# Weight folding moved behind row 4's projection, column 0's pairs moved ahead of row 1, and z double-buffered, in a two-layer graph network on one core

## What was changed

The two loads of weights move from behind the first piece of x to behind the 60th block; the projection's weight, needed first, now travels with the first piece of x. The folding matmuls and the bias sums move behind row 4's projection and write another PSUM bank. The staging area moves from `part` to the buffers `mt`. In the plan's list, the pairs (i, 0) stand ahead of row 1's singles and not behind row 1, where they stood; a pair is used as soon as its operands exist. `z`, `z_off` and `zh` have two buffers each, and ScalarE forms z and z_off before tanh's argument is awaited, not after. Three durations of the plan change too. The diff, cut:

```diff
 BANKS = 4
 HOLDS = 5
 SUMS = 3
+WEIGHTS_LOAD, WEIGHTS_ROW = 60, 4
 FIRST = ((15, 16), (12, 15), (8, 12), (0, 8))
 
-US = {"double": 3.46, "single": 1.74, "block": 2.53, "landing": 2.2, "project": 0.6, "turn": 0.65, "gates": 1.55,
+US = {"double": 3.46, "single": 1.74, "block": 2.49, "landing": 2.2, "project": 0.6, "turn": 0.65, "gates": 1.55,
       "back": 0.45, "flush": 0.75, "norm": 3.6, "root": 0.5, "h": 0.8, "turned": 1.5, "reset": 0.5, "argument": 0.95,
-      "update": 0.95, "keep": 0.95, "tanh": 0.5, "state": 0.95, "y3": 0.5, "halves": 1.0, "hop": 0.2, "begin": 9.0}
+      "update": 0.95, "keep": 0.95, "tanh": 0.5, "state": 0.95, "y3": 0.5, "halves": 1.0, "hop": 0.2, "begin": 9.0, "inputs": 8.0}
 NEVER = 1e9
 PRODUCTS = {"A1": (1,), "D1": (1, 2), "B": (2,), "D3": (3, 2), "A3": (3,)}
 
...
         self.slot_free = [0.0] * SLOTS
         self.slot_loads = [0] * SLOTS
         self.slot_last = [None] * SLOTS
-        self.dma = 0.0
+        self.dma = US["inputs"]
         self.gates_free = 0.0
         self.issued = 0
         self.known = {2: {}, 3: {}}
...
                     self.later(at, "act", "halves", arg, US["halves"])
 
             def update(at):
-                self.gates_free = at if product == 3 else NEVER
+                done.append(at)
+                self.gates_free = max(done) if product == 3 and len(done) == 2 else NEVER
                 self.later(at, "dve", "keep", arg, US["keep"])
 
             def tanh(at):
-                self.later(at, "act", "update", arg, US["update"], update)
+                done.append(at)
+                self.gates_free = max(done) if product == 3 and len(done) == 2 else NEVER
                 self.later(at, "act", "tanh", arg, US["tanh"],
                            lambda at: self.later(at, "dve", "state", arg, US["state"] + 0.45 * (product == 3), state))
 
+            done = []
             self.gates_free = NEVER
-            self.later(after, "act", "reset", arg, US["reset"],
+            self.later(after - 0.3, "act", "update", arg, US["update"], update)
+            self.later(after - 0.5, "act", "reset", arg, US["reset"],
                        lambda at: self.later(at, "dve", "argument", arg, US["argument"], tanh))
 
     def close(self):
...
     def run(self):
         todo = []
         for r in range(NB):
-            todo += [("A1", r, k) for k in range(NB - 1, r - 1, -1)] + [("D1", r, r - 1)] * (r > 0)
-            todo += [("B", r, r)] + [("D1", i, r - 1) for i in range(r + 1, NB) if r]
+            column = [("D1", i, r - 1) for i in range(r + 1, NB) if r]
+            todo += column * (r == 1) + [("A1", r, k) for k in range(NB - 1, r - 1, -1)] + [("D1", r, r - 1)] * (r > 0)
+            todo += [("B", r, r)] + column * (r > 1)
         for r in range(NB - 1, -1, -1):
             todo += [("D3", r, k) for k in range(NB - 1, r, -1)]
             todo += [("A3", i, r + 1 + (r < 2)) for i in range(r + 1 + (r < 2), NB) if r != 1]
...
         @block.sync
         def _(sp):
             for b, (lo, hi) in enumerate(FIRST):
-                sp.dma_start(x1[:, lo:hi, :, :], x[:, lo:hi, :, :]).then_inc(x_in[b], 16)
-                if b == 0:
+                end = hi * KT * C if b else NB * KT * C + C
+                sp.dma_start(x1w[:, lo * KT * C:end], x[:, lo * KT * C:end]).then_inc(x_in[b], 16)
+            for i, load in enumerate(LOADS):
+                if i == WEIGHTS_LOAD:
                     sp.dma_start(staged, staged_in).then_inc(consts_in, 16)
                     sp.dma_start(consts[:, :], consts_in_).then_inc(consts_in, 16)
-            for load in LOADS:
                 row, k = load["block"]
                 slot = load["slot"]
                 if load["after"] is not None:
...
             def update(e):
                 layer = GATES[e][0] - 2
                 act.wait_ge(g_reset, e + 1)
-                if e:
-                    act.wait_ge(g_state, e)
-                nc.scalar.activation(z[:, :], ps_z, ACT.Sigmoid, bias=bias[:, layer, 1:2])
-                nc.scalar.activation(z_off[:, :], ps_z, ACT.Sigmoid, bias=bias[:, layer, 2:3], scale=-1.0).then_inc(g_z, 1)
+                if e >= 2:
+                    act.wait_ge(g_state, e - 1)
+                nc.scalar.activation(z[e % 2][:, :], ps_z, ACT.Sigmoid, bias=bias[:, layer, 1:2])
+                nc.scalar.activation(z_off[e % 2][:, :], ps_z, ACT.Sigmoid, bias=bias[:, layer, 2:3], scale=-1.0).then_inc(g_z, 1)
 
             def tanh(e):
                 act.wait_ge(g_arg, e + 1)
...
                 else:
                     old = part[C:, row, :]
                     dve.wait_ge(g_halves, HALVES[row])
+                if e >= 2:
+                    dve.wait_ge(g_state, e - 1)
                 for s, side in enumerate(SIDES):
-                    last = nc.vector.tensor_tensor(packed(zh[side, :]), packed(z[side, :]), piece(old, s), ALU.mult)
+                    last = nc.vector.tensor_tensor(packed(zh[e % 2][side, :]), packed(z[e % 2][side, :]), piece(old, s), ALU.mult)
                 last.then_inc(g_step, 1)
 
             def state(e):
                 product, row = GATES[e]
                 dve.wait_ge(g_n, e + 1)
-                nc.vector.tensor_tensor(n[e % 2][:, :], n[e % 2][:, :], z_off[:, :], ALU.mult).then_inc(g_step, 1)
+                nc.vector.tensor_tensor(n[e % 2][:, :], n[e % 2][:, :], z_off[e % 2][:, :], ALU.mult).then_inc(g_step, 1)
                 dve.wait_ge(g_step, STEPS_TO["state", e])
                 if e and GATES[e - 1][0] == 2:
                     dve.wait_ge(g_back, FIRST_LAYER[e - 1] + 1)
                     dve.wait_ge(g_halves, HALVES[GATES[e - 1][1]])
-                last = nc.vector.tensor_tensor(h_new[:, :], n[e % 2][:, :], zh[:, :], ALU.add)
+                last = nc.vector.tensor_tensor(h_new[:, :], n[e % 2][:, :], zh[e % 2][:, :], ALU.add)
                 if product == 2:
                     last.then_inc(g_state, 1)
                 else:
...
                     norm(arg)
                 elif stage == "h":
                     h(arg)
+                    if arg == WEIGHTS_ROW:
+                        weights()
                 elif stage == "argument":
                     argument(arg)
                 elif stage == "keep":
...
 
         @block.tensor
         def _(pe):
-            pe.wait_ge(consts_in, 16 * CONSTS)
-            nc.tensor.matmul(ps_f[C:, :G], fold_l[:, 0, :], fold_r[:, 0, :], start=True, stop=True)
-            nc.tensor.matmul(ps_f[:C, :G], fold_l[:, 1, :], fold_r[:, 1, :], start=True, stop=True)\
-                .then_inc(folded, 1)
+            def fold():
+                pe.wait_ge(consts_in, 16 * CONSTS)
+                nc.tensor.matmul(ps_f[C:, :G], fold_l[:, 0, :], fold_r[:, 0, :], start=True, stop=True)
+                nc.tensor.matmul(ps_f[:C, :G], fold_l[:, 1, :], fold_r[:, 1, :], start=True, stop=True)\
+                    .then_inc(folded, 1)
 
             seen = {1: 0, 2: 0, 3: 0}
 
...
                     use(arg)
                 elif stage == "project":
                     project(arg)
+                    if arg == WEIGHTS_ROW:
+                        fold()
                 elif stage == "turn":
                     turn(arg)
                 elif stage == "gates":
```

More of the change, by code:

```diff
@@ L249, in build @@
         part = sb("part", [P, NB, B])
-        x1 = sb("x1", [P, NB, KT, C])
+        x1w = sb("x1w", [P, NB * KT * C + C])
+        x1 = x1w[:, :NB * KT * C].rearrange("p (b k c) -> p b k c", b=NB, k=KT)
         y13 = sb("y13", [P, NB, KT, C])
         y2 = sb("y2", [P, NB, KT, C])
[L256 to L259, removed]
+        consts = sb("consts", [P, P + 2 * G])
+        w0 = [x1w[:C, NB * KT * C:], x1w[C:, NB * KT * C:]]
+        ident = consts[:, :P]
+        wc = [consts[:, P + i * G:P + (i + 1) * G] for i in range(2)]
         bias = sb("bias", [P, 2, 5])
         agg = sb("agg", [P, B // 2])
-        mt = [sb(f"mt{i}", [P, B]) for i in range(SUMS)]
+        mt_all = sb("mt", [P, SUMS, B])
+        mt = [mt_all[:, i, :] for i in range(SUMS)]
         dev = sb("dev", [P, KT, C])
@@ L269, in build @@
         r = sb("r", [P, B // 2])
-        z = sb("z", [P, B // 2])
-        z_off = sb("z_off", [P, B // 2])
-        zh = sb("zh", [P, B // 2])
+        z = [sb(f"z{i}", [P, B // 2]) for i in range(2)]
+        z_off = [sb(f"z_off{i}", [P, B // 2]) for i in range(2)]
+        zh = [sb(f"zh{i}", [P, B // 2]) for i in range(2)]
         n = [sb(f"n{i}", [P, B // 2]) for i in range(2)]
@@ L284, in build @@
         ps_x = ps[:, 2:, :P]
-        ps_f = ps[:, 3, :]
+        ps_f = ps[:, 0, :]
         SIDES = (slice(0, C), slice(C, P))
@@ L314, in spread @@
             return stat(batch, i).unsqueeze(2).to_broadcast([P, (hi - lo) * KT, C])
-        staged = part[:, 10:12, :].rearrange("p a b -> p (a b)")[:, :8 * C + 12]
+        staged = mt_all[:, :, :].rearrange("p a b -> p (a b)")[:, :8 * C + 12]
         fold_l = staged[:C, :2 * C].rearrange("p (l c) -> p l c", l=2)
```

(22 more changed lines are left out.)

## What the kernel has to compute

```python
h = relu(layernorm(x))
x = x + (adj @ h) @ weight                      # product 1
h = relu(layernorm(x))
def ggc(x, adj, W, wih, whh, bih, bhh):
    m = adj @ (x @ W)                           # product 2 (layer 1), product 3 (layer 2)
    gi, gh = m @ wih.T + bih, x @ whh.T + bhh   # split in three: r, z, n
    r, z = sigmoid(i_r + h_r), sigmoid(i_z + h_z)
    n = tanh(i_n + r * h_n)
    return (1 - z) * n + z * x
h1 = relu(ggc(h, adj, W1, ...)); h2 = relu(ggc(h1, adj, W2, ...))
return x + h2
```

## Where the time went without the edit

| | |
|---|---|
| time, median of 3 (range) | 1450.21 us (1449.74 to 1450.26) |
| profiled execution: its time, its span | 1449.14 us, 1447.3 us |
| TensorE busy, VectorE, ScalarE | 1411.5 us (98%), 520.5 (36%), 104.3 (7%) |
| chain that ended last | TensorE 93%, DMA 5%, queue issue 1% |
| block loads | 523 of 1024 KB, 10.3 us from issue to landing |
| weights' loads | 288 KB (constants) and 262 KB (staged) |
| z and z_off on ScalarE | 32 each, mean 470 ns |

### One profiled run, no edit

The page is one execution under the profiler, slowest core; times in us unless marked ns, Lnnn a source line. Parts: engine busy times, 40 slices in busy tenths (PEclk is TensorE's granted clock), DMA queues, the critical chain, the costliest instruction groups (busy, mean ns, idle before and its releaser), DMA issues.

```text
span 1447.3 us, 16422 instructions
## 1 busy us (share of the span) xinstructions
PE 1411.5 (98%) x6884; PEld 477.5 (33%) x6884; DVE 520.5 (36%) x926; ACT 104.3 (7%) x251; POOL 0.2 (0%) x4
## 2 busy tenths in 40 slices
PE   5889999999999999999999999999999999999997
PEld 1223333333333333333333333333333333333332
DVE  6222121221213222333668633431422405011788
ACT  1000000000000000000022111110000101010133
POOL 0000000000000000000000000000000000000000
PEclk9999999999999999999999999999999999999999
DMA  9999999999999999999899999999999999978993
GB/s 379 421 421 421 422 420 422 404 402 373 422 375 371 414 379 371 380 382 344 292 389 422 421 421 421 399 363 399 383 358 422 359 416 362 412 282 313 413 420 130
DMA packets 78554, 554.25 MB, mean 383 GB/s; under 512 B 8721, under 2 KB 10897, under 8 KB 11409
## 3 DMA queue, kind: packets, MB, share of 16 engines
q1 hardware_dynamic: 78480, 553.20, 95.4%
HBM read 551.07 MB, written 2.10 MB: 382 GB/s over the span
## 4 chain that ended last, share of the span: by engine, by line
PE 93%; DMA 5%; SPq 1%; DVE 0%; issue 0%; ACT 0%; DVEq 0%; ACTq 0%
PE acc L694 53%; PE acc L699 35%; DMA raw<-in_blocks 5%; PE ps L745 1%; PE ps L739 1%; PE ps L741 1%; PE ps L721 1%; PE ps L709 1%; PE ps L751 0%; SPq L378 0%; DVE zh L613 0%; SPq L369 0%; DVE n L619 0%; DVE h_new L624 0%; DVE x L631 0%
## 5 line engine op out<-in xcount | busy, mean ns | idle before, releaser
L694 PE MATMUL acc<-raw,y 128*64 128x512 f32 x3584 | 781.5, 593 | 0.6 <-DMA raw<-in_blocks 0.6
L699 PE MATMUL acc<-raw,y 128*64 128x512 f32 x2560 | 573.8, 597 | 21.4 <-DMA raw<-in_blocks 21.4
L694 PEld LDWEIGHTS acc<-raw,y 128*64 128x64 f32 x3584 | 255.1, 137 | 499.0 <-issue 498.1
L699 PEld LDWEIGHTS acc<-raw,y 128*64 128x64 f32 x2560 | 178.6, 137 | 383.4 <-issue 351.2
L530 DVE TENSOR_TENSOR part<-acc,part 64x512 f32<-64x512 f32 x185 | 126.8, 685 | 257.8 <-PE acc L699 244.0
L531 DVE COPY part<-acc 64x512 f32<-64x512 f32 x19 | 13.0, 684 | 335.5 <-PE acc L694 330.6
L539 DVE TENSOR_TENSOR part<-acc,part 64x512 f32<-64x512 f32 x177 | 122.4, 692 | 6.1
L548 DVE TENSOR_TENSOR part<-acc,part 128x512 f32<-128x512 f32 x91 | 62.9, 692 | 171.6 <-PE acc L694 171.4
L405 ACT ACTIVATE st<-st 128x4 f32<-128x4 f32 x16 | 3.3, 205 | 699.6 <-DVE st L582 699.6
L413 ACT COPY mt<-ps 64x256 f32<-64x256 f32 x32 | 11.7, 367 | 355.6 <-PE ps L721 352.2
L420 ACT ACTIVATE r<-ps,bias 128x256 f32<-128x256 f32 x32 | 15.1, 473 | 134.4 <-PE ps L741 134.4
(11 more groups left out here) (63 smaller groups left out, 272.0 us busy)
## 6 DMA issues: line engine op xcount, KB each, us to landing
raw<-in_blocks SPq DMA_DIRECT2D x523, 1024.0 KB, 10.3
out_x<-x SPq DMA_DIRECT2D x16, 128.0 KB, 8.6
x<-in_x SPq DMA_DIRECT2D x1, 1024.0 KB, 9.0
x<-in_x SPq DMA_DIRECT2D x1, 512.0 KB, 6.9
x<-in_x SPq DMA_DIRECT2D x1, 384.0 KB, 5.3
consts<-in_consts SPq DMA_DIRECT2D x1, 288.0 KB, 3.0
part<-in_staged SPq DMA_DIRECT2D x1, 262.0 KB, 2.8
x<-in_x SPq DMA_DIRECT2D x1, 128.0 KB, 2.1
```

The lines of the kernel that those rows point to most:

```text
L694: last = nc.tensor.matmul(bank[side, :], (y13, y2)[half][:, u["k"], kt, :], moving, start=opens and kt == 0, stop=closes and kt == KT - 1)
L699: last = nc.tensor.matmul(bank[side, :], (y13, y2)[half][:, u["k"], kt, :], moving, start=opens and kt < 2, stop=closes and kt >= KT - 2)
```

## Forecast, written ahead of the run

The prediction took TensorE to bound the kernel from the first column of pairs on, and the load queue ahead of that. Its terms, 5.9 - 0.9 + 1.8 + 0.9 = 7.7 us saved, gave 1442.5 us, range 1439.0 to 1446.5.

## Measured

New time over old: 0.9938, so faster.

| kernel | time, median (range) | ratio to before, 95% interval | span of the profiled execution |
|---|---|---|---|
| before | 1450.24 us (1449.74 to 1450.72) | | 1447.3 us |
| changed | 1441.34 us (1440.6 to 1441.37) | 0.9938 [0.9922, 0.9953] | 1439.6 us |

The change saves 8.9 us by the medians and 7.7 us by the two profiled executions; the interval of the ratio allows 6.8 to 11.3 us. The forecast was 7.7 us saved, 1442.5 us, range 1439.0 to 1446.5.

The account below looks back on a forecast made before the run.

Parts of the forecast that it names:

- The start: Rows 1 and 2: column 0's early pairs let 13 us of loads pile up; pair (2,1) begins at 164.0 us, 5.9 us won.
- 1.3 us of queue time: Head of the load queue: 550 KB of weights leave it, worth 1.3 us, already taken off in the 5.9 us.
- The fold: TensorE's busy stream: folding now stands in it, 0.9 us lost.
- The last gates' wait of 3.5 us for z_off: End: two buffers end this wait, but the last flush still comes first, so half is counted, 1.8 us won.
- Another 0.9 us: End: z and z_off, 0.94 us together, leave the stretch between argument and tanh, 0.9 us won.
- The feared outcome: Gates' stretches: gates go before banks are free; three waits cost 10.5 us, giving 1453.0 us; chance of slower 0.04.

## Looking back

### Why the prediction was right, and which of its steps were not

The main cause of the saving is the place of column 0's pairs (blocks used for two products at once, where a single serves one) in the order of work, ahead of row 1's singles: with that part alone put into the kernel before, the time was 1444.40 us against 1449.71. The second is a new order of the gates' work at the end: with it and the second buffers undone, the changed kernel took 1444.55 us against 1441.01 (2.1 us of it the wait of the last gates, 1.3 a lower clock that followed the longer wait in that trace). Moving weights and fold brought nothing that can be measured beside the early pairs: with both back at the head of the program the kernel took 1440.99 us. The total came out near the forecast, 8.9 us against 7.7 by the medians and 7.7 by the profiled executions.

- **The start was foretold as pairs that let loads pile up.** Right. A pair keeps TensorE for 3.43 us and its load the queue for 2.49; a single takes 1.72. Fourteen pairs inside row 1 gave row 1's singles their blocks in advance, the queue bound again at load 60, and the pair behind row 2's singles, pair (2,1), which needs load 61, began at 164.09 us, where 164.0 was forecast and 169.98 had been. With the pairs back in their old place it began at 168.08.

- **The weights were priced at 1.3 us of queue time, from their bytes.** In front of the load that TensorE waits for, the price holds: from the start of load 60's products to pair (2,1) it is 3.86 to 3.93 us in five traces with the weights between the two loads, and 2.57 to 2.59 in four without them there. At the program's head it was too low: without the weights in front the first block's products began at 12.38 us instead of 14.66, 2.3 us earlier. Load 60 was still used at 160.23 us, where 160.2 was forecast, because the 59 loads up to it took 147.9 us, where 59 x 2.49 = 146.9 were counted. Two errors of 0.9 us cancelled, which is luck. That moving the weights wins nothing by itself could have been read from the forecast's own argument: if the queue binds at load 61, only the bytes ahead of it count, not their place. Loaded behind the 74th block, and so no longer ahead of it, they did win: pair (2,1) began at 161.59 us instead of 163.38 to 164.09, and the kernel took 1438.96 us.

- **The fold, the product W @ wih, was priced at 0.9 us in TensorE's stream.** It takes 0.5 us there, 312.24 to 312.71. The 0.9 us were read at the program's head, where the same four matmuls took 0.58 and 0.52 us each instead of 0.37 and 0.32.

- **The last gates' wait of 3.5 us for z_off, a factor that ScalarE forms in the gates before, was put down to the single buffer of z, and half of it, 1.8 us, was to be won by a second one.** The size was nearly right: the starts of the last two gates lie 5.16 us apart before and 3.07 us after, 2.1 us won. The cause was wrong. The profile names z_off because it came last, at 1439.58 us, but tanh's argument of the same gates came at 1439.34, only 0.24 us sooner, and both stood behind an older state on VectorE (2.2 us of elementwise work of earlier gates). With two buffers and the old order the last gates still waited 3.4 us and the kernel took 1444.29 us; with one buffer and the new order they waited 1.4 us and it took 1441.41. The gain is the order of VectorE's work and the earlier place of the gates, which one edit moves together; the second buffers are worth nothing that the times show.

- **Another 0.9 us were to be won because z and z_off leave the stretch between argument and tanh.** They were not in it. At the end of the kernel before, ScalarE forms them from 1441.93 to 1442.78 us, while VectorE forms the argument until 1442.96. From the last gates' start to the last write of x the change won 0.4 us, and the traces show a clock difference there: the last matmul group of the gates took 1.13 us before and 0.66 after.

So the terms were 5.9, -0.9, 1.8 and 0.9 us, and what the two profiled executions show for them is 5.9, -0.5, 2.1 and 0.4. With 0.3 us more ahead of the last two gates, and 0.5 us lost between that pair and the last block or behind the last write, this is the 7.7 us between the spans. Of that half microsecond 0.2 is lost right behind pair (2,1): a later group of that column's pairs, which began at 186.17 us before, begins at 180.50 now, 5.7 us earlier. Why, and where the rest went, wasn't tried; nor is it shown why the medians lie 1.2 us further apart than these two executions. That the end came out at 2.7 us, as the two terms of 1.8 and 0.9 had it, is luck: the new buffers and the place of z were to win it, and neither did.

The feared outcome, gates let go before their banks are free and new waits in the middle of the program, did not come: the trace has no wait of TensorE between pair (2,1) and the last gates.

### What to carry to other kernels

Where a queue binds at a certain load, only the bytes ahead of that load count; moving bytes about in front of it won nothing here, and work that uses more engine time per byte is worth doing early, before work that uses less. This kernel could go further on that road: with column 1's pairs early as well and the weights loaded among them it took 1436.87 us.

A wait is put down to the one releaser that came last. Before buying a buffer to end it, look at when the next-to-last releaser comes; here it came 0.24 us earlier and for the same reason, an older piece of work ahead of it in another engine's list.

### What the runs showed of the hardware

With the two transfers of weights gone from the queue's head the stream of blocks ran earlier: the 20th block's products begin at 61.14 to 61.86 us in three traces with them there, and at 59.34 to 59.81 in seven without (60.76 in an eighth). That is 1.3 to 2.5 us, where 550 KB at the blocks' rate of 2.49 us per 1024 KB give 1.3. The queue issued the first block at 2.59 us in the changed kernel instead of 3.53, and the rate at the head had been low: 196 to 299 GB/s from 4 to 6 us in the three, 366 to 399 in the eight. In the kernel before the stretches from 4 to 8 us show it (last three columns: clock, DMA share, GB/s):

```profile
4.00:6.00 2.00, 0.90 (x4) 0.29 (x4) 1.23 (x6) 0.60 (x2) 0.00 (x0) 1.00 0.80 207
6.00:8.00 2.00, 0.00 (x0) 0.00 (x0) 1.50 (x6) 0.00 (x0) 0.00 (x0) 1.00 1.01 368
```

and in the changed kernel, without the weights there:

```profile
4.00:6.00 2.00, 0.00 (x0) 0.00 (x0) 1.18 (x5) 0.62 (x2) 0.00 (x0) 1.00 0.97 366
```

The page "DMA: Bandwidth & Descriptors" of the Trainium skill, section "Bandwidth", advises batches of at least 1 MiB for three quarters of the peak; the low rate around these transfers of a quarter of that size is in line with it. The figures of that section of the Trainium skill are for loads that GpSimd issues; here SyncE issues them. In the middle of a full queue, at a rate of 411 to 426 GB/s, the weights (518 KB there) cost no more than their bytes say: they widen the step from one load's products to the next's from 2.57 to 2.59 us to 3.86 to 3.93, by 1.3.

TensorE's clock fell to 1.2 GHz within the last gates in all four traces in which they had waited 3.4 to 3.5 us, and in none of the eight in which they had waited 1.4. In the changed kernel with its new order of the gates and its second buffers undone, the granted clock is 0.50 from 1434 to 1438 us, and it is 1.00 from 1429 to 1435 in the changed kernel; the same eight matmuls took 1.13 and 0.66 us. Ahead of pair (2,1) five traces have a wait of 1.9 to 2.0 us, and in one of the five the clock fell behind it too (0.57 on the mean from 164 to 168 us), at a cost of 1.7 us. So a wait can also make what follows it dearer, here by 0.4 to 1.7 us, and not in every execution. The longer matmuls of the fold at the program's head are not explained by that column, which reads 1.00 there.
